# A deformable convolution on eight cores: six groups of units as a loop on TensorE, strips left to right, one buffer of samples

## The edit

TensorE's units 3 to 32 become a loop of 6 rounds of 5 units, whose first instruction stands at a multiple of 256 instructions. For that a round must be the same instructions on the same buffers: every window goes left to right, `samples` holds one window and the whole convolution stands at the window's end, `rows` holds one window in two parts (3 and 2 strips) that are loaded apart, x is transposed strip by strip (8 rows of 32 columns, 40 times) with its differences by strip, and the shifted rows of the windows from 2 on use one slot. At the end of a round TensorE takes off its semaphores what the round has added (`pay`), so that the waits compare with the same numbers in each round. `px_free` and `h_kept` are new: ScalarE waits for its own instruction and then signals. The diff, cut to its core:

```diff
-SPREAD = W + 2 * STRIP
+TROWS = 2 * WROWS
+NEAR_STRIPS = 3
+NEAR = NEAR_STRIPS * STRIP
+HATS_OF = (0, 1, 0, 1, 2)
...
-        SLOTS = 3
-        xt = sb("xt", [C, SLOTS, WROWS, STRIPS, 2 * IC])
-        offs = sb("offs", [C, WROWS, W])
+        xt = sb("xt", [C, TROWS, STRIPS, 2 * IC])
+        offs = sb("offs", [C, WPIX])
         parts = sb("parts", [C, SPLIT, WPIX], BF16)
         HALF = TAPS * 2 * STRIP
         dist = sb("dist", [C, 2, HALF])
-        hats = sb("hats", [C, 2, K, 2 * HALF])
-        samples = sb("samples", [C, QUARTERS, WROWS * K, SPREAD])
+        hats = [sb(f"hats{n}", [C, K, 2 * TAPS * 2 * width]) for n, width in enumerate((STRIP, STRIP, WIDTH[STRIPS - 1]))]
+        samples = sb("samples", [C, QUARTERS, WROWS * K, W])
...
+        AHEAD = 3
+        BLOCK = 256
+        ROUNDS = WINDOWS - 2

         SIDE_ORDER = [("off", 0), ("off", 1)]
-        for w in range(WINDOWS + 1):
-            if w:
-                SIDE_ORDER.append(("conv", w - 1))
+        for w in range(WINDOWS):
             if w + 2 <= LAST:
                 SIDE_ORDER.append(("off", w + 2))
-            if w:
-                SIDE_ORDER += [("h", w - 1, 0), ("h", w - 1, 1)]
+            SIDE_ORDER += [("conv", w), ("h", w, 0), ("h", w, 1)]
...
+                    if w >= 2:
+                        sp.wait_ge(side_filled, side_number("off", w - 1 if w > 2 else 0))
...
+                    for to, lo, hi, loaded, strips in ((near, 0, 2 * NEAR, near_loaded, NEAR_STRIPS), (distant, 2 * NEAR, 2 * W, far_loaded, STRIPS)):
+                        at_least(sp, py_filled, 2 * (STRIPS * (w - 1) + strips) if w else 0)
+                        for i in range(STREAMS):
+                            half, xy = divmod(i, 2)
+                            sp.dma_start(to[IC * i:IC * i + QUARTERS * SPLIT, :, :],
+                                         table[w, :, :, TAPS * xy:TAPS * xy + TAPS, half * 2 * W + lo:half * 2 * W + hi].rearrange("g s k x -> (g s) k x")
+                                         ).then_inc(loaded, 16)
...
-                def differences(m):
-
-                    s, before = m % SLOTS, (m - 1) % SLOTS
-                    pool.wait_ge(turned, m + 1)
-                    own = xt[:, s, :, :, :]
-                    if m:
-                        nc.gpsimd.tensor_tensor(xt[:, before, WROWS - 1, :, IC:], own[:, 0, :, 0:IC], xt[:, before, WROWS - 1, :, 0:IC], ALU.subtract)
-                    nc.gpsimd.tensor_tensor(own[:, 0:WROWS - 1, :, IC:].rearrange("p r t c -> p (r t) c"), own[:, 1:, :, 0:IC].rearrange("p r t c -> p (r t) c"),
-                                            own[:, 0:WROWS - 1, :, 0:IC].rearrange("p r t c -> p (r t) c"), ALU.subtract).then_inc(diff_made, 1)
-
-                for m in range(WINDOWS + 1):
-                    differences(m)
+                def differences(u):
+
+                    pool.wait_ge(turned, u + 1)
+                    own = xt[:, :, strip_of(u)[1], :]
+                    nc.gpsimd.tensor_tensor(own[:, 0:TROWS - 1, IC:], own[:, 1:, 0:IC], own[:, 0:TROWS - 1, 0:IC], ALU.subtract).then_inc(diff_made, 1)
+
+                for u in range(UNITS):
+                    differences(u)
...
+                def px_read(u, half):
+
+                    act.wait_ge(dist_made, 2 * u + half + 1)
+                    act.sem_inc(px_free, 1)
...
-                    nc.scalar.activation(hh[:, WINDOWS * n + w, :], whence[:, :], ACT.Copy).then_inc(side_drained, 1)
+                    nc.scalar.activation(hh[:, WINDOWS * n + w, :], whence[:, :], ACT.Copy).then_inc(h_kept, 1)
+                    act.wait_ge(h_kept, 2 * w + n + 1)
+                    act.sem_inc(side_drained, 1)
...
+                spent = {}
+
+                def need(s, total):
+
+                    at_least(pe, s, total - spent.get(s.name, 0))
+
+                def totals(units, windows):
+
+                    done = STRIPS * windows + STRIPS - 2
+                    return ((tilt_made, 4 * units), (diff_made, units), (evicted, PAIRS * (units - 1)), (px_free, 2 * units + 4), (near_loaded, ROW_LOADS * (windows + 2)),
+                            (far_loaded, ROW_LOADS * (windows + 1)), (shifted_next, SHIFT_LOADS * windows), (side_drained, side_number("off", 1) - 1 + 4 * windows))
+
+                def pay(units, windows):
+
+                    for s, total in totals(units, windows):
+                        if total > spent.get(s.name, 0):
+                            pe.sem_inc(s, spent.get(s.name, 0) - total)
+                        spent[s.name] = total
...
+                def unit(u):
+
+                    w, i = strip_of(u)
                     fill(u)
                     if u + 2 < UNITS:
                         positions_x(u + 2, 1)
-                    if w and i == 0:
-                        pe.wait_ge(evicted, PAIRS * u)
-                        pe.wait_ge(side_drained, side_number("conv", w - 1) - 1)
-                        convolve(w - 1, (0, 1))
-                    elif w and i == 1:
-                        convolve(w - 1, (2, 3)).then_inc(side_filled, 1)
-                    elif i == 2 and w + 2 <= LAST:
+                    if i == 3 and w + 2 <= LAST:
                         offsets(w + 2)
-                    elif w and i in kept_in(w):
-                        project(w - 1, i - kept_in(w)[0])
+                    elif w and i in (1, 2):
+                        project(w - 1, i - 1)
                     if u + 2 < UNITS:
                         positions_y(u + 2)
                     if u + 3 < UNITS:
                         positions_x(u + 3, 0)
-                own = strip_of(UNITS - 1)[1]
-                pe.wait_ge(side_drained, side_number("conv", LAST) - 1)
-                for t in range(STRIPS):
-                    if t != own and (t == 0 or t - 1 == own):
-                        convolve(LAST, range(WROWS), FIRST_X[t], FIRST_X[own] if own > t else W)
-                pe.wait_ge(evicted, PAIRS * UNITS)
-                convolve(LAST, range(WROWS), FIRST_X[own], FIRST_X[own] + WIDTH[own]).then_inc(side_filled, 1)
+                    if i == STRIPS - 1 and w < LAST:
+                        need(evicted, PAIRS * (u + 1))
+                        need(side_drained, side_number("conv", w) - 1)
+                        convolve(w, range(WROWS)).then_inc(side_filled, 1)
+
+                for u in range(AHEAD):
+                    unit(u)
+                pay(AHEAD, 0)
+                pe.addr_align(BLOCK, max_nops=0)
+                with pe.Fori(0, ROUNDS):
+                    for u in range(AHEAD, AHEAD + STRIPS):
+                        unit(u)
+                    pay(AHEAD + STRIPS, 1)
+                for s, total in totals(AHEAD + STRIPS * ROUNDS, ROUNDS):
+                    spent[s.name] = total
+                for u in range(AHEAD + STRIPS * ROUNDS, UNITS):
+                    unit(u)
+                own = STRIPS - 1
+                need(side_drained, side_number("conv", LAST) - 1)
+                convolve(LAST, range(WROWS), 0, FIRST_X[own])
+                need(evicted, PAIRS * UNITS)
+                convolve(LAST, range(WROWS), FIRST_X[own], W).then_inc(side_filled, 1)
                 project(LAST, 0, ps_side)
-                pe.wait_ge(dist_made, 2 * UNITS)
+                need(px_free, 2 * UNITS)
...
+                def turn(u):
+
+                    w, t = strip_of(u)
+                    if w == LAST:
                         dve.wait_ge(below_loaded, 16)
-                    at_least(dve, fill_made, STRIPS * (m - 2))
-                    lo, s = WROWS * m, m % SLOTS
-                    many = STRIPS - 1
-                    own = xd[:, lo:lo + WROWS, 0:PATCH]
-                    strips = bass.AP(own.tensor, own.offset, [list(own.ap[0]), [XW, WROWS], [STRIP, many], [1, PATCH]])
-                    nc.vector.transpose(xt[:, s, :, 0:many, 0:IC], strips)
-                    nc.vector.transpose(xt[:, s, :, many, 0:IC], xd[:, lo:lo + WROWS, XW - PATCH:]).then_inc(turned, 1)
...
+                        for lo, hi in ((0, NEAR), (NEAR, W)):
+                            to = offs[:, :].rearrange("p (h m) -> p h m", h=2)[:, :, 2 * lo:2 * hi].rearrange("p h (r x) -> p h r x", r=2)
+                            made = nc.vector.tensor_tensor(to, ps_side[:, :].rearrange("p (h r x) -> p h r x", h=2, r=2)[:, :, :, lo:hi],
+                                                           posc[:, lo:hi].unsqueeze(1).unsqueeze(1).to_broadcast([C, 2, 2, hi - lo]), ALU.add)
+                        made.then_inc(split_step, 1)
...
                         if w + 1 <= LAST:
                             split(w + 1, 4)
                             split(w + 1, 5)
-                        if w >= 2:
-                            summed(w - 2, 1)
-                    elif i == 1 and w:
                         add(w - 1)
-                    elif i == 2 and w + 2 <= WINDOWS:
-                        turn(w + 2)
-                    elif i > 2 and w + 2 <= LAST:
```

(111 more changed lines are left out.)

24 lines of the change are left out of this document (10 added, 14 removed).

## The computation

```python
xd = relu(group_norm(conv1x1(x, w1), g1, b1))          # 32 channels, 128x128
offset = conv3x3(xd, w_off)                            # 18 channels: dy, dx of 9 taps
py, px = gy + ky + dy, gx + kx + dx                    # where each tap of each pixel reads
sampled = the four corners around (py, px) of xd, each by (1 - |distance|) in y and x, 0 outside
out = einsum('bckhw,ock->bohw', sampled, w_def) + xd
y = relu(group_norm(conv1x1(out, w3), g3, b3)) + x
```

## Baseline

| | before |
|---|---|
| median of 3 runs | 457.9 us |
| the profiled execution: time, span of its slowest core (5) | 459.65 us, 457.9 us |
| spans of the 8 cores | 445.7 to 457.9 us |
| PE busy | 352.8 us (77%), 8816 matmuls |
| DVE busy | 234.0 us (51%) |
| ACT busy | 194.7 us (43%) |
| POOL busy | 23.0 us (5%) |
| DMA | 54.93 MB, 120 GB/s over the span |
| DMA, instructions (q8) | 71 packets, 1.16 MB |

### Profiler output for the unedited kernel

One profiled execution on the slowest core, in us unless ns is written; L12 is line 12 of the kernel. 1 busy time (PEld: TensorE's weight loads), 2 busy tenths in 40 slices (PEclk: granted clock), 3 DMA queues, 4 the chain that ended last, 5 costly groups with the idle time before them and its releaser, 6 DMA issues. The chain is left out here.

```text
span 457.9 us, 19310 instructions; the slowest of 8 cores (445.7 to 457.9 us)
## 1 busy us (share of the span) xinstructions
PE 352.8 (77%) x8816; PEld 191.5 (42%) x8816; DVE 234.0 (51%) x502; ACT 194.7 (43%) x335; POOL 23.0 (5%) x37
## 2 busy tenths in 40 slices
PE   0585997979989887897798889988898797877200
PEld 0132433433424353455445547455465465555000
DVE  1141755656577473256556546664646643541281
ACT  1130231313311405448556566665646665652170
POOL 4000000000000130010100100101001001000000
PEclk9986887878888885579999979999969988989755
DMA  7999999997000433330231312313210041030047
GB/s 194 332 328 330 323 327 325 328 332 233 3 2 9 108 74 81 76 86 13 69 86 35 88 42 67 97 25 84 59 42 4 3 111 29 5 72 4 6 117 250
DMA packets 25942, 54.93 MB, mean 120 GB/s; under 512 B 6064, under 2 KB 12080, under 8 KB 25728
## 3 DMA queue, kind: packets, MB, share of 16 engines
q1 hardware_dynamic: 25328, 53.07, 39.1%
q10 hardware_dynamic: 432, 0.37, 0.3%
q0 software_dynamic: 96, 0.20, 0.2%
HBM read 40.71 MB, written 5.96 MB: 102 GB/s over the span
## 5 line engine op out<-in xcount | busy, mean ns | idle before, releaser
L984 PE MATMUL ps_taps<-hats,xt 32*32 32x168 f32 (+5 forms) x5760 | 121.2, 328 | 24.0 <-issue 20.4
L1105 DVE SCALAR_TENSOR_TENSOR hats<-ps_py,hats 128x504 f32<-128x504 f32 (+1 forms) x160 | 90.9, 630 | 89.5 <-ACT hats L889 49.1
L984 PEld LDWEIGHTS ps_taps<-hats,xt 32*32 32x32 f32 x5760 | 91.4, 109 | 52.7 <-issue 43.6
L899 ACT ACTIVATE samples<-ps_taps 128x672 f32<-128x672 f32 (+1 forms) x80 | 54.4, 683 | 89.0 <-PE ps_taps L984 88.9
L882 ACT ACTIVATE dist<-ps_px,neg 128x504 f32<-128x504 f32 (+1 forms) x80 | 51.7, 646 | 30.7 <-PE ps_px L950 30.6
L391 PE MATMUL ps_y<-xr,w_in 128*32 128x480 f32 x256 | 41.7, 743 | 16.1 <-DMA xr<-in_x 14.7
L889 ACT ACTIVATE hats<-dist,one 128x504 f32<-128x504 f32 (+1 forms) x80 | 50.2, 685 | 0.1
L950 PE MATMUL ps_px<-rows,selb 32*128 32x504 bf16 (+1 forms) x80 | 32.0, 400 | 11.0 <-ACT dist L882 6.7
L524 DVE BATCH_NORM_STATS2 y2stat<-ps_y 128x6 f32<-128x480 f32 x32 | 20.8, 657 | 33.9 <-PE ps_y L391 33.6
L323 ACT ACTIVATE xd<-ps_y 128x256 f32<-128x256 f32 x16 | 6.2, 385 | 63.7 <-PE ps_y L400 63.7
L994 PE MATMUL ps_side<-samples,wrot 128*32 128x128 f32 (+2 forms) x864 | 28.3, 276 | 2.1 <-issue 2.0
(11 more groups left out here) (200 smaller groups left out, 370.0 us busy)
## 6 DMA issues: line engine op xcount, KB each, us to landing
xr<-in_x SPq DMA_DIRECT2D x16, 1920.0 KB, 21.1
shared<-xd SPq DMA_DIRECT2D x93, 66.0 KB, 2.1
out<-hh SPq DMA_DIRECT2D x16, 256.0 KB, 4.1
xres<-in_xown SPq DMA_DIRECT2D x10, 256.0 KB, 4.1
offset_rows<-parts SPq DMA_DIRECT2D x32, 54.0 KB
rows<-offset_rows SPq DMA_DIRECT2D x32, 54.0 KB
others<-in_patches SPq DMA_DIRECT2D x1, 1536.0 KB, 18.4
shared<-in_xown SPq DMA_DIRECT2D x6, 256.0 KB, 4.4
```

Of the source, the lines that this page charges most:

```text
L899: nc.scalar.activation(samples[:, 2 * pair:2 * pair + 2, :, first:first + p], ps_s[:, 2 * pair:2 * pair + 2, 0:WROWS * K * p].rearrange("p ...
L984: mm = nc.tensor.matmul(ps_s[IC * j:IC * j + IC, g, lo * p:(hi + 1) * p], xt[own, row // WROWS % SLOTS, row % WROWS, t, part], taps[n][own ...
L1105: nc.vector.scalar_tensor_tensor(hats[:, u % 2, m, own], ps_py[:, half, 0:n], 0.0, hats[:, u % 2, 0, own], towards, ALU.mult).then_inc(til ...
```

## Expected

TensorE was taken to set the sampling stage's pace, busy 27.5 of 32 us. Gaps saved, part given back, signals and returns, last strip: 457.9 - 12.7 + 2.5 + 2.0 - 0.8 = 448.9, say 449 us; 8 times in 10 between 438 and 464.

## Timing with the edit

The kernel now needs 1.1% less time.

The changed kernel takes 455.39 us (median of 8 runs, 451.86 to 457.39) where the one before took 460.28 us in 8 runs (457.61 to 463.9). The ratio is 0.9888, with a 95% interval from 0.9842 to 0.9934: 1.1% faster. Some executions of any kernel run in a slower state; the ratios leave these out, so they are not exactly the quotients of the medians.

What follows compares the result with a forecast made beforehand.

Steps and rivals of the forecast that it cites:

- The blocks stay: TensorE's loop: a round, just under 7 instruction blocks, stays resident once fetched, so rounds two to six run without the gaps.
- 5/8 of 20.4 us: TensorE's gaps before fills: 5 of 8 windows run without them, saving 12.7 us, nearly all on the path.
- its way to the other side: Loop returns: blocks don't stay, five returns wait about 2.2 us each, 20 gaps remain; some 468 us; slower by over 1%: 0.21.
- The returns: Round ends: six returns, semaphores and ScalarE's wait for its own instruction before the second eviction together cost 2 us.
- the convolution at the window's end waits for the eviction for which the next fill waited before: Window's end on TensorE: the convolution takes over the next fill's wait for the eviction; no term in the sum.
- The narrow last strip: End of the sampling stage: the last strip is now the narrow one, worth 0.8 us.
- The transposes: VectorE: transposes grow from 6.8 to some 16 us, about 0.4 us each, but spare time makes them cost about nothing.

## Looking back

### Why the prediction was right about the blocks and wrong about the price of the new order

**The main cause of the measured outcome.** The loop saves about 12 us and the order of work that it needs costs about 7: the same new layout written out without the loop took 469.5 us beside 461.4 (ratio 1.0158), and with the loop 455.4 beside 460.3 (ratio 0.9888). The forecast had 8.9 us less, 449 from 457.9; it got 4.9, from 460.3 to 455.4.

**The blocks stay: right.** The forecast read the 20 gaps of TensorE before the fills as late instruction blocks, and held it likeliest that a round of just under 7 blocks stays once fetched. Instruction packets fell from 71 to 37, with none from 224 to 366 us. With two windows in a round, some 14 blocks, 74 packets were fetched and the kernel took 472.9 us. The Trainium skill, "Runtime: NRT & Kernel Launch", section "Instruction fetch mechanics", has blocks of 16 KiB with 256 instructions and room for 2048 instructions on TensorE, thus eight blocks; by that size a round of 7 fits and one of 14 does not, and the traces agree. The same section also says that the memory holds only two such blocks; 142 us without a packet, in a loop of seven blocks, show otherwise for TensorE.

**"5/8 of 20.4 us": near in size, by another way.** The forecast took 12.7 us of idle time off the five resident rounds. A window in the middle took 31.7 us in the new layout without the loop and 28.7 with it, so five rounds saved about 15 us (5 x 3.0). But only 0.9 of these 3.0 us is idle time of TensorE (4.9 us in a window without the loop, 4.0 with it): 2.1 us of block gaps went and 1.5 us of waits ended by the tilts came, most of it at the round's head. The other 2.1 us is busy time of the same matmuls (26.8 and 24.7 us), at a granted clock of 0.93 and 0.97. So the block gaps went as forecast, and that 12.7 comes near 15 is in part luck.

**The entry: not in the sum.** The jump to the loop's aligned head costs one gap of 4.4 to 6.0 us on every core. Without the alignment this gap was gone, but then one or two of the five returns missed on each core, each with a gap of 4.6 to 6.6 us and 9 packets more, and the kernel took 471.3 us. The forecast named such a miss only as its way to the other side, with 2.2 us for each; the measured one is more than double.

**The returns: about 1 us each.** The forecast had 2 us for ScalarE's new signal, the six returns and the semaphores together. The fill at the head of rounds two to six, and the first one behind the loop, wait 1.2 to 1.45 us each, which the same layout without the loop doesn't show: up to 8.1 us in all, of which a part would be a wait for the eviction. ScalarE's signal, put alone into the kernel before, cost nothing (ratio 0.9995 [0.9958, 1.0033]).

**The failed step: "the convolution at the window's end waits for the eviction for which the next fill waited before".** The sum put nothing down for it. That the wait moved is true, and it is not the point. In the kernel before, in the middle windows every unit had a piece of side work on TensorE (half a convolution, the offsets or a projection) between its two x positions, and in that time ScalarE read the first one. The whole convolution at the window's end leaves the next window's first unit without any, and stands itself behind all positions of its unit, where it covers nothing. TensorE waited for ScalarE before the x positions 14.4 us (18 times) instead of 6.7 (7 times). Putting the convolution in one piece in the kernel before, with nothing else changed, cost 1.67% [1.13%, 2.21%], the size of what the whole new layout costs (1.58%). So I hold the lost cover for the main part of the layout's cost; the two runs have the same sign and size, but no run gave the cover back within the new layout, and the waits themselves are about half of the loss in that run: TensorE's idle time grew by 3.7 us and its busy time by 4.1, at a lower granted clock (0.90 instead of 0.93).

**The narrow last strip: 0.8 us gained, forecast; 0.5 us lost, measured.** From the start of the last fill to the end of the last projection it was 11.2 us before and 11.7 after. The fill itself got shorter, but what follows it grew from 6.5 to 9.7 us: in the kernel before, the last fill held a block gap of its own (1.3 to 1.9 us), and now two stand behind it. TensorE goes through the narrow strip's fill and the last convolution faster than the blocks arrive. The kernel after, core 1:

```profile
407.91 2.02 PE L1011 MATMUL ps_taps<-hats,xt 32*32 32x96 f32 x144 [1.53 <-ACT samples L897]
409.86 1.15 PE L1020 MATMUL ps_side<-samples,wrot 128*32 128x112 f32 x34
...
412.43 2.28 PE L1020 MATMUL ps_side<-samples,wrot 128*32 128x112 f32 x128 [1.43 <-issue]
...
416.16 0.44 PE L1020 MATMUL ps_side<-samples,wrot 128*32 128x16 f32 x30 [1.45 <-issue]
```

Between the two gaps stand exactly 128 matmuls, which with their 128 weight loads are the 256 instructions of a block.

**The transposes: right.** 15.2 us instead of 6.8 on VectorE, at 436 ns each where 0.4 us was forecast, and no wait of TensorE is ended by a transpose.

**The ledger.** About -15 us in the five resident rounds, +5 at the entry and +7 for the layout, the tail among it, make -3 us, against -5 measured. The gaps at the returns are already in the 28.7 us of a window. The terms come from single executions whose granted clocks differ (mean 0.869 over the cores in the new layout without the loop, 0.898 in the kernel after), and don't add up closer than that. From the first fill to the end of the last projection, in the profiled executions, means of 8 cores:

| kernel | length | TensorE busy | TensorE idle | granted clock |
|---|---|---|---|---|
| before | 244.8 us | 204.5 us | 40.3 us | 0.93 |
| before, convolution in one piece | 252.6 us | 208.7 us | 43.9 us | 0.90 |
| new layout without the loop | 259.7 us | 214.0 us | 45.7 us | 0.89 |
| after | 247.2 us | 200.3 us | 46.8 us | 0.92 |

The layout added idle and busy time. The loop took off none of the idle time over the whole stage, as the entry and the returns gave back what the blocks had cost, and 13.7 us of the busy time. A part of that goes with the clock; that the loop itself raised the clock was not shown. The forecast counted idle time alone.

### What to carry to other kernels

Where an engine shows short gaps that no semaphore ends, once per 256 instructions, a loop whose body fits the instruction memory with its head on a block boundary removes them; count its blocks, and read the result from the packets of the instruction queue and not from the time alone. Then price what the loop asks of the layout: small side work between two dependent steps is cover, and drawing it together into one place cost 7.7 us here where TensorE's idle time grew by 3.7. An entry by a jump cost one large gap here (about 5 us) and a resident round saved about 3, so the loop needs some rounds to pay. Compare busy time and granted clock too, and not the gaps alone.

### What the runs showed of the hardware

- A jump to a block that isn't there costs TensorE 4.4 to 6.6 us (entries and returns, in all three kernels with a loop), far more than the 0.3 to 3.0 us by which a block is late in a straight line. The Trainium skill, "Runtime: NRT & Kernel Launch", section "Instruction fetch mechanics", says that a taken branch outside the window forces a fetch before execution goes on; the traces agree, with this price.
- Without alignment the same loop kept its blocks at some returns and lost them at others, on each core at different ones (46 or 55 packets). What decides it was not found.
- The clock falls with such a gap. Granted clock in the kernel after, core 4, in the 5.8 us around the entry gap, in the fill behind it, and in the 8 us after that:

```profile
188.00:193.80 5.80, 0.41 (x1) 0.00 (x0) 1.90 (x5) 1.68 (x4) 0.65 (x1) 0.50 0.42 103
193.90:197.80 3.90, 3.90 (x145) 2.91 (x145) 0.00 (x0) 0.00 (x0) 0.00 (x0) 0.58 0.02 4
198.00:206.00 8.00, 7.16 (x208) 3.80 (x211) 4.70 (x10) 6.41 (x12) 0.22 (x1) 1.00 0.19 44
```

  The fill behind the gap took 3.95 us, near the lower level of 1.2 GHz, where the same fill takes 2.68 us at the full clock of 2.4 GHz. So this gap of 5.48 us cost some 6.75 in all. But fills of 3.9 us also stand where no large gap went before (at 329.65 us on the same core, behind a gap of 0.21), and what lowered the clock there was not tested.
